# Attention by half heads: one shared set of keys and values per batch, and a new order of TensorE's work in a step

**Trace summary.** How to read it: one execution, slowest core, us unless ns; L and a number is a source line. 1 busy time by engine, 2 the same in 40 slices (tenths; PEclk the granted TensorE clock), 3 DMA queues, 4 the chain that set the end, 5 groups by cost and what they waited for, 6 DMA issues and landing times.

```text
span 1022.4 us, 28246 instructions
## 1 busy us (share of the span) xinstructions
PE 845.6 (83%) x9985; PEld 589.7 (58%) x9985; DVE 828.7 (81%) x1523; ACT 641.9 (63%) x1232; POOL 634.7 (62%) x626
## 2 busy tenths in 40 slices
PE   1199963799999999999999999999999988269970
PEld 1188951256556556555655555555565687269970
DVE  6756585699999999999999999999999866625562
ACT  2276742677777777777777677678777753147640
POOL 4840625378778778777877767777786822470614
PEclk9999986899999999999999999999999998569995
DMA  9843211000000000000000000000000000043222
GB/s 255 217 125 88 74 46 26 0 2 2 2 0 1 0 0 0 0 0 1 1 2 1 0 0 0 0 0 0 0 0 1 2 2 2 29 120 102 72 71 56
DMA packets 50771, 33.15 MB, mean 32 GB/s; under 512 B 5096, under 2 KB 48256, under 8 KB 50704
## 3 DMA queue, kind: packets, MB, share of 16 engines
q1 hardware_dynamic: 46608, 23.83, 8.7%
q0 software_dynamic: 4096, 8.40, 2.9%
HBM read 17.79 MB, written 14.42 MB: 32 GB/s over the span
## 4 chain that ended last, share of the span: by engine, by line
PE 62%; DVE 14%; issue 7%; POOL 7%; ACT 6%; DMA 2%; ACTq 0%; POOLq 0%; DVEq 0%; SPq 0%
PE bank L990 8%; PE bank L991 8%; PE bank L1005 8%; PE duo L974 7%; PE bank L1007 4%; PE bank L974 3%; POOL sorted_in L447 3%; PE bank L741 3%; PE bank L743 3%; PE bank L742 3%; ACT work L670 3%; POOL heads L460 3%; PE bank L834 2%; DVE work L1384 2%; DVE work L1365 2%
## 5 line engine op out<-in xcount | busy, mean ns | idle before, releaser
L515 POOL TENSOR_TENSOR work<-work 128x512 f16<-128x512 f32 x221 | 239.2, 1095 | 127.4 <-ACT work L698 127.4
L1374 DVE TENSOR_REDUCE tilemax<-duo 128x1 f32<-128x512 f32 x320 | 206.3, 673 | 10.6 <-PE duo L974 10.6
L698 ACT ACTIVATE work<-bank 128x512 f32<-128x512 f32 x256 | 152.1, 594 | 97.7 <-PE bank L991 96.1
L990 PE MATMUL bank<-work 128*128 128x512 f16 x512 | 194.7, 380 | 15.8 <-DVE work L1384 14.7
L991 PE MATMUL bank<-work 128*128 128x512 f16 x512 | 194.0, 379 | 0.0
L460 POOL DMA_INDIRECT heads<-sorted_out,slot x64 | 65.3, 1021 | 124.5 <-DMA sorted_out<-work 106.3
L1374 DVE TENSOR_REDUCE tilemax<-bank 128x1 f32<-128x512 f32 x192 | 129.5, 674 | 1.6 <-PE bank L974 0.6
L974 PE MATMUL duo<-work 128*128 128x512 f16 x320 | 122.2, 382 | 1.7 <-DVE work L1361 1.7
L515 POOL TENSOR_TENSOR plow<-xl 128x512 f16<-128x512 f32 x95 | 107.1, 1142 | 19.0 <-ACT xl L698 19.0
L1005 PE MATMUL bank<-work 128*128 128x129 f16 x1024 | 114.4, 220 | 0.4 <-ACT acc_sb L687 0.4
L1262 DVE TENSOR_TENSOR work<-work 128x512 f16<-128x512 f32 x92 | 63.3, 691 | 60.6 <-ACT work L593 59.2
(11 more groups left out here) (229 smaller groups left out, 2438.3 us busy)
## 6 DMA issues: line engine op xcount, KB each, us to landing
heads<-sorted_in SPq DMA_DIRECT2D x44, 128.0 KB, 3.0
sorted_out<-work SPq DMA_DIRECT2D x44, 128.0 KB, 1.8
heads<-ffn_w SPq DMA_DIRECT2D x8, 512.0 KB, 7.3
sorted_in<-work SPq DMA_DIRECT2D x24, 128.0 KB, 2.1
x<-attn_z SPq DMA_DIRECT2D x4, 256.0 KB, 4.3
sorted_in<-heads,slot POOLq DMA_INDIRECT x64, 2.2
heads<-sorted_out,slot POOLq DMA_INDIRECT x64, 2.5
y<-x SPq DMA_DIRECT2D x4, 256.0 KB, 2.4
```

The source lines that it names most:

```text
L515: pool.tensor_tensor(plow[s % RING], prob[s % RING], hi, ALU.subtract).then_inc(plow_pool, 1)
L698: act.activation(prob[s % RING], bank[3 + s % 2][:, :], ACT.Exp, scale=SCALE).then_inc(exp_done, 1)
L990: pe.matmul(bank[3 + s % 2][:, :], k1[i][:, c], q1[i][:, t], start=True, stop=False)
L1374: dve.tensor_reduce(tilemax[i][:, n:n + 1], extra(f)[:, :], AX.X, ALU.max).then_inc(smax_red, 1)
```

**Old kernel.**

| what | value |
| --- | --- |
| median of three runs | 1018.83 us (1018.47 to 1019.13) |
| the profiled execution, time / span | 1024.12 us / 1022.4 us |
| PE, DVE, ACT, POOL busy in the span | 83%, 81%, 63%, 62% |
| PE, DVE, ACT, POOL busy from 300 to 400 us (heads) | 96.5, 96.3, 75.2, 75.9 us of 100 |
| granted clock from 260 to 800 us | 1.00 |
| ACT exponential 128x512 (L698) | 0.594 us x256, the rest 0.60 |
| ACT query high part 128x512 (L670), copy of maxima rows (L680) | 0.68 us, 0.27 us |
| POOL low part 128x512 (L515) | 1.04 to 1.13 us |
| DVE low part 128x512 (L1409), x3 a head | 0.91 to 1.36 us |
| DVE row of maxima (L1384), value low part (L1370) | 1.08 us, 0.69 us, each once a head |
| DVE low part of a query or key half (L1361, L1365) | 0.75 us, four a head |
| PE fp32 transposes 128x128 (L760) | four in 1.13 us |
| DMA from issue to landing, medians by line | 1.8 to 4.3 us (128 and 256 KB), 7.3 us (512 KB) |

**Reference program.**

```python
x = x + 0.5 * ffn(layernorm(x))      # 8 experts of 128->512->128, top 2
x = x + attn(layernorm(x))
x = x + 0.5 * ffn(layernorm(x))

def attn(z):                         # 16 heads of 64, 2 batches of 1024 rows
    q = z @ wq @ fcq_w + fcq_b       # wq, wk, wv: 128x64; fcq_w, fck_w, fcv_w: 64x1024
    k = z @ wk @ fck_w + fck_b
    v = z @ wv @ fcv_w + fcv_b
    attn = softmax(einsum('bihd,bjhd->bhij', q, k) / 8)
    return einsum('bhij,bjhd->bihd', attn, v) @ fco_w + fco_b
```

**Change tried.** Attention is reordered algebraically. The keys of a batch, u = z @ wk, are shared by all heads: the head's key weights are folded into a query weight `g` (fcq_w times fck_w transposed, by head), and the head's key bias into a per-row `shift` of the maxima. The values z @ wv are shared too, with fcv_w folded into the output weights `fo`. The per-head 'k' and 'v' fills are gone; the folding is done once, in fp32 on TensorE, beside the first experts' blocks. A head is two units of 512 queries with 8 steps each. In each step PE does scores, then the values of five steps earlier, then in steps 0, 1, 3 and 6 a 128x1024 score tile for a maximum, or in step 2 the query projection. VectorE takes one 1024-wide maximum per tile (8 a head instead of 16 of 512). Maxima rows go into q2 by a small DMA per unit instead of the VectorE multiplication. The value product with the high part is 65 + 64 columns in two matmuls instead of 129 in one. Accumulators fit one bank per unit, so GpSimd's addition of halves is gone. Loads of sorted blocks and gathered rows share semaphores in pairs.

```diff
-        FILLS = [('q', 0), ('k', 0), ('q', 1), ('m', 0), ('k', 1), ('m', 1), ('m', 2), ('m', 3), ('m', 4), ('m', 5), ('m', 6), ('m', 7), ('m', 8), ('m', 9), ('m', 10), ('m', 11), ('m', 12), ('m', 13), ('m', 14), ('m', 15), ('r', 0), ('v', 0)]
-        PE_FILLS = [([], [0]), ([1, 2], []), ([], []), ([3, 4], [5, 6]), ([7], []), ([8], []), ([9, 10], []), ([], [11]), ([12], [13]), ([14], [15]), ([16], [17]), ([], [18]), ([], [19]), ([], []), ([], [20, 21]), ([], [])]
-        ACT_FILLS = [[0], [1, 2, 3], [4], [], [], [], [5, 6], [], [], [7, 8, 9], [], [10, 11, 12, 13, 14, 15, 16, 17, 18], [], [19, 20], [21], []]
-        DVE_FILLS = [[0, 1, 2], [3, 4], [5, 6], [], [7, 8], [9, 10], [], [11, 12, 13, 14, 15], [16, 17, 18, 19], [], [], [], [20, 21], [], [], []]
-
-        PV_AT = [[-7], [-6, -5], [-4], [-3, -2, -1], [], [0], [], [], [1], [2, 3], [4], [], [5], [6], [], [7, 8]]
-        ACC_STEP, ADD_STEP, NORM_STEP = (4, 5, 13)
-        DVE_SPLITS = (10, 13, 15)
-
-
-        QK = [f for f, (kind, _) in enumerate(FILLS) if kind in "qk"]
...
+        UNITS = HALVES * NH
+        TILE_AT, QUERY_AT = (0, 1, 3, 6), 2
...
+        LAG, ACC_STEP, NORM_STEP = 5, 5, 7
+        QHI_STEP, QLO_STEP = 3, 4
...
+            def max_row(u):
+                h, c = divmod(u, HALVES)
+                sp.wait_ge(maxrows_ready, u + 1)
+                sp.dma_start(q2[h % 2][DK:DK + 1, c * TGW:(c + 1) * TGW], maxrows[c][:, :]).then_inc(mrow_in, 16)
...
+            def query_high(u_, h, c, i, b):
+                hq, iq, half = (h + 1, 1 - i, 1) if c == 0 else (h + 2, i, 0)
+                if there(u_ + 1):
+                    act.wait_ge(maxrows_done, u_ + 2)
+                    wait(act, mrow_in, 16 * u_)
+                    act.activation(maxrows[1 - c][:, :], extra(c, 2)[0:TPG, TGW:TGW + P], ACT.Copy).then_inc(maxrows_ready, 1)
+                if there(u_ + 3):
+                    if half == 0:
+                        hx = column(act, hq, b[3])
+                        wait(act, q_lo, HALVES * (hq - 1))
+                        act.activation(hbias[iq][:, :], qbias[:, ds(hx, 1)], ACT.Copy).then_inc(hbias_ready, 1)
+                        act.wait_ge(hbias_ready, hq + 1)
+                    act.wait_ge(q_done, u_ + 4)
+                    act.activation(q1[iq][:, half * TGW:(half + 1) * TGW], extra(c, 2)[:, 0:TGW], ACT.Identity,
+                                   bias=hbias[iq][:, 0:1]).then_inc(q_hi, 1)
+            def copy_acc(u_, c):
+                act.wait_ge(pv_done, STEPS // HALVES * (u_ + 1))
+                wait(act, head_ready, u_ - 1)
+                act.activation(acc_sb[:, c * TPG:(c + 1) * TPG, :],
+                               bank[c][:, 0:TPG * AW].rearrange("p (n c) -> p n c", c=AW), ACT.Copy).then_inc(acc_out, 1)
+            def head(h, i, b, last=False):
                 for s in range(STEPS):
+                    c, e = divmod(s, STEPS // HALVES)
+                    u_ = HALVES * h + c
+                    if e == ACC_STEP and there(u_ - 1):
+                        copy_acc(u_ - 1, 1 - c)
                     act.wait_ge(st_done, STEPS * h + s + 1)
                     wait(act, pv_done, STEPS * h + s + 1 - RING)
...
+            def attn_weights(c):
+                if c == 0:
+                    pe.wait_ge(attn_in, 16 * ATTN_DMAS)
+                if c < 3:
+                    wait(pe, turned_read, c)
+                    for k in range(PAIRS):
+                        last = pe.transpose(bank[7][:, k * DK:(k + 1) * DK], fqkv_32[:, c, k * P:(k + 1) * P],
+                                            ident[0:DK, 0:DK])
+                    last.then_inc(turned_done, 1)
+                elif c < 5:
+                    if c == 3:
+                        pe.wait_ge(turned_read, 3)
+                    else:
+                        pe.wait_ge(gl_split, 1)
+                    r = slice((c - 3) * DK, (c - 2) * DK)
+                    for k in range(PAIRS):
+                        last = pe.matmul(bank[7][:, k * DK:(k + 1) * DK], of_head(0, 2 * k + c - 3), turned[1][r, k, 0, :],
+                                         start=(k == 0), stop=True, skip_group_check=True)
+                    last.then_inc(g_done, 1)
+                else:
+                    pe.wait_ge(gl_split, 2)
+                    pe.wait_ge(bias_ready, 4)
+                    for a in range(2):
+                        for k in range(PAIRS):
+                            pe.matmul(bank[7][:, a * H + 2 * k:a * H + 2 * k + 2],
+                                      turned[1 - a][:, k, :, :].rearrange("p r d -> p (r d)"), qkcol[:, a, k, :],
+                                      start=(a == 0 and k == 0), stop=True, skip_group_check=True)
+                    pe.matmul(bank[7][:, 2 * H:3 * H], falling[:, E - 1:E].to_broadcast([P, P]), qkprod[:, :],
+                              start=False, stop=True, skip_group_check=True).then_inc(small_done, 1)
+            def out_weights(n):
+                if n == 0:
+                    pe.wait_ge(obias_in, 32)
+                    pe.wait_ge(small_read, 4)
+                wait(pe, fo_low, n - 1)
+                for m in range(4):
+                    h = n // 2 + 2 * (n % 2 * 4 + m)
+                    r = slice(h % 2 * DK, h % 2 * DK + DK)
+                    last = pe.matmul(bank[7 - n % 2 * 2][:, m * P:(m + 1) * P], of_head(2, h),
+                                     fo_32[r, h // 2 * D:(h // 2 + 1) * D], start=(m == 0), stop=True,
+                                     skip_group_check=True)
+                last.then_inc(w_done, 1)
...
+            def v_product(b):
+                for j in range(JB):
+                    t = slice((b * JB + j) * P, (b * JB + j + 1) * P)
+                    mm3(bank[4 + b][:, j * DK:(j + 1) * DK], xh[:, t], xl[:, t], pwh[:, 2, 0, :], pwl[:, 2, 0, :],
+                        start=(j == 0), inc=v_done if j == JB - 1 else None)
...
+            def query(u_, h, c, i, b):
+                hq, half, bq = (h + 1, 1, b[2]) if c == 0 else (h + 2, 0, b[3])
+                dst = extra(c, 2)
+                if there(u_ + 1) or there(u_ + 3):
+                    wait(pe, smax_red, upto(TPG * UNITS, TPG * (u_ + 2) + 1))
+                if there(u_ + 1):
+                    pe.wait_ge(negmax_ready, u_ + 2)
+                    pe.matmul(dst[0:TPG, TGW:TGW + P], negmax[1 - c][:, :], ident16[:, :], start=True,
+                              stop=True).then_inc(maxrows_done, 1)
+                if there(u_ + 3):
+                    hx = column(pe, hq, bq)
+                    gh_, gl_ = (m[:, ds(hx * P, P)] for m in (g_h, g_l))
+                    uu = u[0][:, bq * SEQ + half * TGW:bq * SEQ + (half + 1) * TGW]
+                    pe.matmul(dst[:, 0:TGW], gh_, uu, start=True, stop=False)
+                    pe.matmul(dst[:, 0:TGW], gl_, uu, start=False, stop=True).then_inc(q_done, 1)
+            def tile_scores(u_, h, c, i, b, n):
+                if not there(u_ + 2):
+                    return
+                k = n + n // 2
+                dst = extra(c, k)
+                if n == 0:
+                    wait(pe, smax_red, TPG * (u_ + 1) + 3)
+                    pe.wait_ge(q_hi, u_ + 3)
+                elif n == 1:
+                    wait(pe, smax_red, TPG * (u_ + 1) + 4)
+                elif n == 2:
+                    wait(pe, smax_red, TPG * (u_ + 2) + 2)
                 else:
+                    wait(pe, q_lo, upto(UNITS, u_ + 4))
+                    wait(pe, maxrows_ready, u_ + 2)
+                for half in range(HALVES):
+                    kk = u[1][:, b[2] * SEQ + half * TGW:b[2] * SEQ + (half + 1) * TGW]
+                    last = pe.matmul(dst[:, half * TGW:(half + 1) * TGW],
+                                     q1[1 - i][:, (c * TPG + n) * P:(c * TPG + n + 1) * P], kk, start=True, stop=True)
+                last.then_inc(smax_done, 1)
+            def scores(h, i, b, s):
+                c, j = divmod(s, JB)
+                if j == 0:
+                    pe.wait_ge(q_lo, HALVES * h + c + 1)
+                    pe.wait_ge(mrow_in, 16 * (HALVES * h + c + 1))
                 wait(pe, exp_done, STEPS * h + s - 1)
+                k, t = slice(b * SEQ + j * P, b * SEQ + (j + 1) * P), slice(c * TGW, (c + 1) * TGW)
+                pe.matmul(bank[2 + s % 2][:, :], u[1][:, k], q1[i][:, t], start=True, stop=False)
+                pe.matmul(bank[2 + s % 2][:, :], keys_h[:, k], q2[i][:, t], start=False, stop=True).then_inc(st_done, 1)
+            def values(h, b, s):
+                c, j = divmod(s, JB)
+                if j == 0:
+                    wait(pe, acc_out, HALVES * h + c - 1)
                 pe.wait_ge(*split_count(h, s))
                 hi = prob[s % RING].bitcast(BF16).rearrange("p (n t) -> p n t", t=2)[:, :, 1]
                 for t in range(TPG):
+                    dst = bank[c][:, t * AW:(t + 1) * AW]
+                    r = slice(t * P, (t + 1) * P)
```

(246 more changed lines are left out.)

429 lines of the change are left out of this document (150 added, 279 removed).

**Estimate beforehand.** The prediction took TensorE and VectorE, both close to full in the heads, as the bound: 1018.8 - 64 (2.0 us less over 32 heads) + 8 given back is about 963 us, range 942 to 988.

**Outcome.** Slower: a run takes 7.4% more time than it did.

The changed kernel takes 1094.61 us (median of four runs, 1092.78 to 1095.92) beside 1018.98 us: a ratio of 1.0738 (95% interval 1.0719 to 1.0758), 7.4% slower where 963 us was forecast. The profiled execution took 1092.78 us, its span 1091.0 us.

The account below looks back on a forecast made before the run.

Parts of the forecast that it names:

- falls to about 16.7 us: VectorE in a head, from 20.2 us: eight maxima of about 1.2 us replace sixteen of 0.672; row product and three low parts go.
- the two-operand product of the maxima row: VectorE in the heads: the row product, put at 1.08 us, goes from its work.
- TensorE's content, 17.0 us a head: TensorE in a changed head: 52 x 0.216 + 16 x 0.35 and two small matmuls, 17.0 us.
- 17.6 us a head in all: Heads: both engines still close to full; 17.6 us a head expected, 2.0 less than the 19.6 before.
- 64 was forecast: All 32 heads together: 2.0 us less a head, 64 us saved.
- the delay through ScalarE of 0.3 us a unit: Step 3 of a unit: ScalarE's burst (exponential, maxima row, query) delays the scores of step 6 by some 0.3 us.
- The 18.3 us given for a head before: TensorE in a head of the old kernel: 56 x 0.216 + 16 x 0.35 + 0.47, about 18.3 us.
- The split of 129 columns into 65 and 64 is free: Value product on TensorE: three matmuls of such width take 0.09 us, as the pair did before.
- 8 us given back outside the heads, 5 for folding beside the first experts and 3 on the way into the first unit: Outside the heads: fp32 folding where TensorE is full, 5 us; shared products and first maxima in series, 3 us.
- The small DMA of the maxima as the way to the other side: Unit's end: landing after 4.3 us, with late scores starving ScalarE and GpSimd, gives about 1033 us; chance of slower 0.05.

**Why the prediction was wrong.**

The main cause: two new VectorE instructions on four elements a lane, which add the key-bias shift to the row maxima and subtract it again, each read two operands from SBUF and wait for the GpSimd instruction that is running. They took 0.86 and 0.96 us on average instead of the 0.16 us that they need, and they stand in a ring of waits between VectorE and TensorE that set the time of a unit (half a head, 512 queries). The changed kernel took 1094.6 us, against 1019.0 before. With these two replaced by one negation that reads one operand (the shift is left out) it took 967.4 us, against 1021.7 for the kernel before on the same chip; with them left in place and GpSimd's instructions cut from 512 to 64 columns (most of the low part is left out) they took 0.16 us each and the kernel 968.4 us. So these two instructions turn a gain of 54 us into a loss of 76. The changed kernel's own trace agrees: from 300 to 800 us every one of them ends 0.02 us after the end of a GpSimd instruction, and the first two of each, ahead of GpSimd's work in the heads, took 0.16 us.

The Trainium skill, page SBUF — State Buffer, section "Who interferes with whom", states it: "A DVE instruction with two SBUF inputs contends with a GpSimd instruction that reads SBUF, not with one that only writes it". The runs agree with the first half: 0.96 us with full GpSimd instructions, 0.16 us with short ones, and 0.16 us for the reduction that has one operand, beside full ones. No run here tests the second half.

Point by point, as the prediction had it:

- *VectorE's work in a head "falls to about 16.7 us"*: this is the step that failed. By the measured means a unit holds 4 x 1.216 for the maxima, 0.86 + 0.96 for the two small instructions, 0.17 + 1.07 for reciprocal and normalisation, 0.73 for the query's low part and about 1.1 for one and a half low parts: 9.7 us, 19.5 a head. With 0.16 us for each of the two small instructions the same sum is 8.2 us, 16.5 a head. So the forecast left no room for a wait on GpSimd; it names no price for these two. The warning was in the trace of before: the two-operand product of the maxima row, of which 1.08 us was used as if it were the instruction's own cost, took 1.58 us where a GpSimd instruction had begun just ahead of it. Where it began first it took 0.68 us, and GpSimd's instruction took 1.40 to 1.54 us instead of 1.04. One of each in the kernel before (start us, us, ...):

```profile
294.79 1.04 POOL L515 TENSOR_TENSOR plow<-xl 128x512 f16<-128x512 f32 x1 [0.57 <-ACT xl L698]
294.80 1.57 DVE L1384 TENSOR_TENSOR work<-maxrows,tilemask 8x1024 f16<-8x1024 f16 x1
...
275.62 0.68 DVE L1384 TENSOR_TENSOR work<-maxrows,tilemask 8x1024 f16<-8x1024 f16 x1
275.66 1.54 POOL L515 TENSOR_TENSOR plow<-xl 128x512 f16<-128x512 f32 x1 [0.62 <-ACT xl L698]
```

- *The ring through VectorE was not followed.* The prediction set the sums of TensorE and VectorE side by side and looked for delays at ScalarE and at a small DMA. But TensorE's query row, the matmul that turns the negated maxima into rows, waits for the reduction of its unit's first score tile, which stands in VectorE's queue behind all of these small instructions: they lie on the path, although VectorE is idle for about a sixth of the time. The ring took 10.5 to 10.7 us a unit of 512 queries, where TensorE alone needs 8.8 (the unit with the negation).
- *TensorE's content, 17.0 us a head, and 17.6 us a head in all*: the total is what the kernel reaches once the waits are gone, and partly by luck. With the one-operand negation a unit is 8.81 us, 17.6 us a head, and the heads take 559.8 us, 63.9 less than before; 64 was forecast. But TensorE is busy throughout in these 17.6 us: its content was set too low by up to 0.6 us a head (twelve value matmuls take 0.37 us instead of 0.35, 0.3 us over 16 steps, and the query step 0.59), and the delay through ScalarE of 0.3 us a unit, which made up for it in the sum, did not show. The 18.3 us given for a head before add up to 18.2.
- *The split of 129 columns into 65 and 64 is free*: nearly, it costs 0.02 us a step.
- *8 us given back outside the heads, 5 for folding beside the first experts and 3 on the way into the first unit*: near in sum, not in its parts. It was 7.2 us up to the end of the first experts and 0.7 from there to the first exponential; 1.9 us were gained behind the heads.
- *The small DMA of the maxima as the way to the other side*: it is not what happened. The time did end above the 1033 us named for it, but from 300 to 800 us neither the changed kernel nor the one with the negation shows TensorE waiting for it.
- *The order of TensorE's work in a step* is not the main cause: with the tile or query row ahead of the values the kernel took 1082.1 us, 1.1% less, still 6% over before.

Nine of the 64 units took 12.2 us, because TensorE ran a part of each at half clock. Stretches of the changed kernel around one of them (828.0 to 840.2 us), and one of 100 us without any (length, then busy us of PE, PEld, DVE, ACT, POOL, then granted clock, DMA share, GB/s):

```profile
826.00:829.00 3.00, 1.17 (x11) 0.57 (x8) 3.00 (x3) 0.44 (x1) 0.53 (x1) 0.99 0.00 0
829.00:832.20 3.20, 3.20 (x30) 1.96 (x29) 2.00 (x4) 1.99 (x5) 1.04 (x1) 0.50 0.00 0
832.20:838.00 5.80, 5.80 (x83) 3.63 (x81) 4.38 (x7) 3.50 (x7) 4.43 (x5) 0.99 0.00 0
...
500.00:600.00 100.00, 82.95 (x1143) 52.37 (x1142) 90.48 (x102) 52.61 (x109) 61.07 (x61) 1.00 0.01 2
```

After the wait of 1.83 us at the query row the granted clock is 0.50, the lower of its two levels (1.2 of 2.4 GHz), for about 3.2 us and then full again. In most other units the same wait is followed by full clock; what sets the nine apart was not looked into. With the one-operand negation TensorE has no such waits and the granted clock is 1.00 in the heads. So of the 127 us by which the negation shortens the heads (686.4 to 559.8), the nine long units make about 9 x (12.2 - 10.6) = 14 us, and the rest, some 113 us, is the ring of 10.5 to 10.7 us that became a unit of 8.8.

**What to carry to other kernels.**

An instruction on VectorE that read two operands from SBUF beside GpSimd's work there cost 0.96 us here in place of 0.16, nearly a whole GpSimd instruction of 1.04 us, for four elements a lane. Where both engines are busy, write small steps with one SBUF operand, or move them off the ring. When the sums of all engines come close to each other, follow one buffer around (who frees it, what stands ahead of that in the queue) before adding sums. A mean over short and long instances of one instruction, 0.68 and 1.58 us here, is a sign of a wait inside its recorded duration.

**What was not expected of the hardware.**

The wait counts as busy time: the profile shows VectorE at work for 0.96 us on four elements, and next to no idle time before it (1.6 us over 46 of them), so neither the waits nor the busy share of GpSimd (61%) point to it. It can also lock into step: all 46 instances of negmax between 300 and 800 us took 0.961 to 0.966 us, since rowmax is let go when one GpSimd instruction ends and the next of 1.04 us has been running for 0.09 to 0.10 us when negmax begins.
